# State-space scan and table-coded feed-forward on eight cores: index tiles coded once per pair and spread inside SBUF, gate statistics and the exponential of A moved

**Profiler page.** The page is one execution under the profiler, slowest core; times in us unless marked ns, Lnnn a source line. Parts: engine busy times, 40 slices in busy tenths (PEclk is TensorE's granted clock), DMA queues, the critical chain, the costliest instruction groups (busy, mean ns, idle before and its releaser), DMA issues. The chain is left out here.

```text
span 229.0 us, 3880 instructions; the slowest of 8 cores (219.8 to 229.0 us)
## 1 busy us (share of the span) xinstructions
PE 202.2 (88%) x1456; PEld 114.1 (50%) x1456; DVE 196.7 (86%) x325; ACT 166.7 (73%) x271; POOL 99.2 (43%) x58
## 2 busy tenths in 40 slices
PE   6999499984999889999799996998793699999994
PEld 2443134642655345455355563554351388777761
DVE  0698349999799699998999999989969999999953
ACT  2066547985497988998979999879559568988230
POOL 0300004378729827857785589547450120222100
PEclk9999956998899999999999999999798899999999
DMA  6567350336496974897779979999200000000002
GB/s 119 120 163 252 142 183 4 92 93 195 83 214 196 255 186 128 238 261 225 200 165 222 240 172 236 220 216 196 92 3 0 1 0 3 1 0 3 0 0 92
DMA packets 13554, 29.83 MB, mean 130 GB/s; under 512 B 4416, under 2 KB 4800, under 8 KB 13536
## 3 DMA queue, kind: packets, MB, share of 16 engines
q1 hardware_dynamic: 8592, 21.93, 31.0%
q0 software_dynamic: 2016, 7.47, 17.9%
q10 hardware_dynamic: 2928, 0.19, 1.0%
HBM read 22.87 MB, written 0.56 MB: 102 GB/s over the span
## 5 line engine op out<-in xcount | busy, mean ns | idle before, releaser
L865 PE MATMUL bank<-plane,table 128*64 128x512 fp8e4 (+1 forms) x896 | 103.8, 391 | 4.9 <-DVE plane L641 4.9
L325 POOL TENSOR_TENSOR h<-du,b_rows 128x2048 f32<-128x2048 f32 x15 | 69.2, 4613 | 41.1 <-DVE plane L641 29.2
L707 DVE TENSOR_TENSOR_SCAN h<-bank,h 128x512 f32<-128x512 f32 x64 | 74.1, 1206 | 7.2 <-ACT bank L428 7.1
L865 PEld LDWEIGHTS bank<-plane,table 128*64 128x64 f16 x896 | 52.7, 114 | 50.8 <-issue 11.8
L641 DVE TENSOR_SCALAR plane<-idx_s,side_mask 128x1024 uint16<-128x1024 uint16 (+1 forms) x112 | 51.0, 522 | 0.9 <-ACT idx_s L419 0.7
L428 ACT ACTIVATE bank<-delta,neg_a 128x512 f32<-128x512 f32 x64 | 41.8, 692 | 0.1
L412 ACT CAST w_gu<-bank 128x512 f16<-128x512 f32 (+1 forms) x44 | 24.5, 585 | 13.1 <-PE bank L865 12.9
L419 ACT ACTIVATE idx_s<-idx_in 128x1024 uint16<-128x1024 int32 (+1 forms) x28 | 29.5, 1054 | 1.6 <-DMA idx_in<-in_idx_dn 0.9
L985 PE MATMUL bank<-xt_hi,w_gu 128*128 128x256 f16 (+1 forms) x176 | 29.9, 273 | 0.6 <-ACT xt_hi L563 0.5
L940 PE MATMUL bank<-consts,h 128*128 128x128 f32 x128 | 20.3, 286 | 7.4 <-DVE h L707 6.8
L530 ACT ACTIVATE pair<-bit,lut_s,lut_d 128x512 f32<-128x512 int16 x35 | 25.5, 804 | 0.0
(11 more groups left out here) (108 smaller groups left out, 167.9 us busy)
## 6 DMA issues: line engine op xcount, KB each, us to landing
idx_in<-in_idx_gu SPq DMA_DIRECT2D x20, 512.0 KB, 4.7
b_rows<-b_scratch SPq DMA_DIRECT2D x7, 512.0 KB, 5.5
acc_d<-y_part POOLq DMA_DIRECT2D x7, 512.0 KB, 6.5
z_t<-y_part POOLq DMA_DIRECT2D x6, 512.0 KB, 5.9
idx_in<-in_idx_dn SPq DMA_DIRECT2D x12, 256.0 KB, 5.7
xg_sb<-in_x_gate SPq DMA_DIRECT2D x1, 1024.0 KB, 13.7
idx_in<-in_idx_gu SPq DMA_DIRECT2D x2, 384.0 KB, 5.2
idx_d<-in_idx_dn POOLq DMA_DIRECT2D x1, 640.0 KB, 6.8
```

The costliest lines, as they stand in the source:

```text
L325: pool.tensor_tensor(h[:, n % HSLOTS], du[:], b_rows[:, g % 2, n % GRP:n % GRP + 1, :].to_broadcast([P, ET, L]), ALU.mult).then_inc(S["db_ ...
L707: dve.tensor_tensor_scan(h[:, n % HSLOTS, et, :], decay_bank(n, et)[:], h[:, n % HSLOTS, et, :], 0.0, ALU.mult, ALU.add).then_inc(S["scan_ ...
L865: m = pe.matmul(bank[DEC_BANK[k % 3]][side * HALF:(side + 1) * HALF, 0:w] .rearrange("p (c n) -> p c n", c=cuts), table[:, b * PLANES + q, ...
```

**Old kernel.**

| what | value |
|---|---|
| median of 3 runs | 228.42 us (227.04 to 229.67) |
| profiled execution | 230.82 us, span of its slowest core 229.0 us, the cores 219.8 to 229.0 us |
| TensorE busy | 202.2 us (88%) |
| VectorE busy | 196.7 us (86%) |
| ScalarE busy | 166.7 us (73%) |
| GpSimd busy | 99.2 us (43%) |
| granted TensorE clock, mean of the cores | 0.95 to 0.97 |
| DMA, over the span | 29.83 MB, 130 GB/s |

**Computes.**

```python
# layer 1: selective scan over 512 tokens, 512 channels (DI), 16 states (DS)
u = silu(conv1d(in_proj_w @ ctx) + conv_b)
dt_lo, Bm, Cm = split(x_proj_w @ u)
delta = softplus(dt_proj_w @ dt_lo + dt_proj_b)
A = -exp(A_log)
state = state * exp(delta * A) + (delta * u) * Bm      # per token
y = sum_n state_n * Cm_n + D * u
x = x + swap(y * silu(layernorm(x)))                   # the gate: layernorm, then silu
# layer 2: feed-forward whose weights are lut[idx], lut of 16 numbers
gate, up = hx @ lut[gate_idx].T, hx @ lut[up_idx].T    # hx = layernorm(x), idx (1376, 512) int32
x = x + (silu(gate) * up) @ lut[down_idx].T            # idx (512, 1376) int32
```

**Patch.** The index tiles go in pairs. Each of a pair's tiles is loaded once, to one half of the partitions (`load_pair`); one activation codes both (`cast(p)`, 14 instead of 28, into the new tile `code`); four DMAs inside SBUF spread the codes so that each tile again stands on both halves (`spread`, into an `idx_s` of twice the size); and `planes` waits for the spread of its tile. ScalarE codes pair p after the copies of tile 2p-3. The statistics of the gate's layer norm move on VectorE from behind the scans of state 0 to the front, ahead of `du`, and `norm_gate` on GpSimd from behind state 1's product to before it. `exp(A_log)` moves on ScalarE behind the four softplus and the table load that follows them, and GpSimd's negation of it comes after `norm_gate`.

```diff
-            idx_s = sb("idx_s", [P, 2, KG * P], U16, stack=decoding)
+            code = sb("code", [P, KG * P], U16, stack=decoding)
+            idx_s = sb("idx_s", [P, 2, 2, KG * P], U16, stack=decoding)
...
+        def pair_count(p):
+            return 32 * (p // 2 + 1)
+
+        def code_after(s):
+            return [(s + 3) // 2] if s % 2 == 1 and s + 3 < NS else []
...
         def _(sp):
-            def load_idx(s):
...
+            def load_pair(p):
+                if p >= 2:
+                    sp.wait_ge(S["idx_cast"], p - 1)
+                for t in range(2):
+                    s = 2 * p + t
+                    dst = idx_in[t * HALF:(t + 1) * HALF, p % 2, 0:width(s)]
+                    if s < NH:
+                        src = idx_gu[0:HALF, gu_col(s):gu_col(s) + width(s)]
...
+                    sp.dma_start(dst, src).then_inc(idx_loaded[p % 2], 16)
+
+            def spread(p):
+                w = width(2 * p)
+                sp.wait_ge(S["idx_cast"], p + 1)
+                if p >= 2:
+                    sp.wait_ge(S["planes_ready"], PLANES * 2 * (p - 1))
+                for t in range(2):
                     for side in range(2):
...
+                        sp.dma_start(idx_s[side * HALF:(side + 1) * HALF, p % 2, t, 0:w],
+                                     code[t * HALF:(t + 1) * HALF, 0:w]).then_inc(code_spread[p % 2][t], 16)
...
-            load_idx(0)
-            load_idx(1)
+            load_pair(0)
+            load_pair(1)
             sp.dma_start(xg_sb[:], x_gate.rearrange("(s p) h -> p s h", p=P)).then_inc(S["xg_loaded"], 16)
-            load_idx(2)
-            load_idx(3)
+            for p in range(2):
+                spread(p)
+                load_pair(p + 2)
...
         def _(pool):
...
-            pool.wait_ge(S["setup_act"], 1)
-            pool.tensor_scalar(neg_a[:], neg_a[:], -1.0, 1.0, ALU.mult, ALU.mult).then_inc(S["nega_ready"], 1)
...
+            norm_gate()
+            pool.wait_ge(S["setup_act"], 1)
+            pool.tensor_scalar(neg_a[:], neg_a[:], -1.0, 1.0, ALU.mult, ALU.mult).then_inc(S["nega_ready"], 1)
+
             for n in range(1, DS):
...
-                if n == GATING - 1:
-                    norm_gate()
...
         def _(act):
...
-            def cast(s):
-                act.wait_ge(idx_loaded[s % 2], idx_count(s))
-                if s >= 2:
-                    act.wait_ge(S["planes_ready"], (s - 1) * PLANES)
-                w = width(s)
-                act.activation(idx_s[:, s % 2, 0:w], idx_in[:, s % 2, 0:w], ACT.Exp, scale=LN2)\
+            def cast(p):
+                w = width(2 * p)
+                act.wait_ge(idx_loaded[p % 2], pair_count(p))
+                if p >= 1:
+                    for t in range(2):
+                        act.wait_ge(code_spread[(p - 1) % 2][t], pair_count(p - 1))
+                act.activation(code[:, 0:w], idx_in[:, p % 2, 0:w], ACT.Exp, scale=LN2)\
                     .then_inc(S["idx_cast"], 1)
...
-                if i == 2:
-                    cast(1)
+            cast(1)
             act.wait_ge(S["vec_loaded"], 48)
-            act.activation(neg_a[:], neg_a[:], ACT.Exp).then_inc(S["setup_act"], 1)
             act.preload_act_table_set("softplus")
...
             act.preload_act_table_set("exp_and_others")
+            act.activation(neg_a[:], neg_a[:], ACT.Exp).then_inc(S["setup_act"], 1)
...
                         copy_units(s)
-                        if s + 2 < NS:
-                            cast(s + 2)
+                        for p in code_after(s):
+                            cast(p)
...
         def _(dve):
...
             def planes(s, first=0, end=PLANES):
                 w = width(s)
-                dve.wait_ge(S["idx_cast"], s + 1)
+                dve.wait_ge(code_spread[s // 2 % 2][s % 2], pair_count(s // 2))
...
             planes(1)
 
-            def gate_stats():
-                dve.wait_ge(S["xg_loaded"], 16)
-                for st in range(ST):
-                    dve.bn_stats(stats[:, st, :], xg_sb[:, st, :]).then_inc(S["zstat"], 1)
...
+            dve.wait_ge(S["xg_loaded"], 16)
+            for st in range(ST):
+                dve.bn_stats(stats[:, st, :], xg_sb[:, st, :]).then_inc(S["zstat"], 1)
...
             dve.wait_ge(S["halves_ready"], 1)
             for et in range(ET):
...
                 scans(n)
                 for s in range(SCAN_STEPS[n], SCAN_STEPS[n + 1]):
                     planes(s)
-                if n == 0:
-                    gate_stats()
```

More of the change, by code:

```diff
@@ L199, in mamba_ffn @@
         idx_loaded = [sem(f"idx_loaded{i}") for i in range(2)]
+        code_spread = [[sem(f"code_spread{i}{t}") for t in range(2)] for i in range(2)]
         in_loaded = [sem(f"in_loaded{k}") for k in range(KM)]
@@ L229, in early @@
             return max(0, SCAN_STEPS[n + 1] - SCAN_STEPS[n] - 1)
-        def idx_count(s):
-            return sum(16 if t < NH else 32 for t in range(s % 2, s + 1, 2))
+        def pair_count(p):
+            return 32 * (p // 2 + 1)
+        def code_after(s):
+            return [(s + 3) // 2] if s % 2 == 1 and s + 3 < NS else []
         def decay_bank(n, et):
@@ L239, in _ @@
         def _(sp):
-            def load_idx(s):
-                if s >= 2:
-                    sp.wait_ge(S["idx_cast"], s - 1)
-                if s < NH:
-                    w = width(s)
[L245 to L248, removed]
+            def load_pair(p):
[6 more added lines that the diff above has]
+                        src = idx_gu[0:HALF, gu_col(s):gu_col(s) + width(s)]
+                    else:
+                        j = s - NH
+                        dst = dst.rearrange("p (a h) -> p a h", a=2)
+                        src = idx_dn[:, j * HID:(j + 1) * HID].rearrange("(a p) h -> p a h", a=2)
+                    sp.dma_start(dst, src).then_inc(idx_loaded[p % 2], 16)
[5 more added lines that the diff above has]
+                for t in range(2):
                     for side in range(2):
-                        sp.dma_start(idx_in[side * HALF:(side + 1) * HALF, s % 2, :].rearrange("p (a h) -> p a h", a=2),
-                                     idx_dn[:, j * HID:(j + 1) * HID].rearrange("(a p) h -> p a h", a=2))\
-                            .then_inc(idx_loaded[s % 2], 16)
+                        sp.dma_start(idx_s[side * HALF:(side + 1) * HALF, p % 2, t, 0:w],
+                                     code[t * HALF:(t + 1) * HALF, 0:w]).then_inc(code_spread[p % 2][t], 16)
             for k in range(KM):
@@ L270, in _, with load_b @@
             sp.wait_ge(S["xp_ready"], ET)
-            for g in range(NGRP):
+            sp.dma_start(b_rows[:, 0, 0], b_d[0, :].partition_broadcast(P)).then_inc(S["b_first"], 16)
+            sp.dma_start(b_rows[:, 0, 1], b_d[1, :].partition_broadcast(P)).then_inc(b_loaded[0], 16)
+            def load_b(g):
                 if g >= 2:
-                    for s in range(SCAN_STEPS[(g - 2) * GRP], SCAN_STEPS[(g - 1) * GRP]):
-                        if s + 2 < NS:
-                            load_idx(s + 2)
                     sp.wait_ge(S["db_done"], (g - 1) * GRP - 1)
[L277 to L285, removed]
+                sp.dma_start(b_rows[:, g % 2], b_d[g * GRP:(g + 1) * GRP, :].partition_broadcast(P))\
+                    .then_inc(b_loaded[g % 2], 16)
+            load_b(1)
+            for n in range(DS):
+                for s in range(SCAN_STEPS[n] if n else 1, SCAN_STEPS[n + 1]):
+                    for p in code_after(s):
+                        spread(p)
+                        if p + 2 < NS // 2:
+                            load_pair(p + 2)
+                if n % GRP == 0 and n // GRP + 2 < NGRP:
+                    load_b(n // GRP + 2)
+            sp.wait_ge(S["idx_cast"], NS // 2)
             sp.dma_start(out_sb[:], x_own.rearrange("(c p) h -> p c h", p=P)).then_inc(S["x_loaded"], 16)
@@ L490, in _ @@
             decay(DEC_RING)
-            cast(2)
             for tt in range(TT):
@@ L515, in _ @@
                         copy_units(1)
-                        cast(3)
+                        for p in code_after(1):
+                            cast(p)
                     weigh(n)
@@ L640, in planes @@
                     by = SHIFTS[q]
-                    dve.tensor_scalar(plane[:, s % 2, q, 0:w], idx_s[:, s % 2, 0:w], abs(by), side_mask[:, 0:1],
+                    dve.tensor_scalar(plane[:, s % 2, q, 0:w], idx_s[:, s // 2 % 2, s % 2, 0:w], abs(by), side_mask[:, 0:1],
                                       ALU.logical_shift_left if by > 0 else ALU.logical_shift_right,
@@ L673, in _ @@
             planes(1)
-            def gate_stats():
-                dve.wait_ge(S["xg_loaded"], 16)
-                for st in range(ST):
-                    dve.bn_stats(stats[:, st, :], xg_sb[:, st, :]).then_inc(S["zstat"], 1)
[L679 to L685, removed]
+            dve.wait_ge(S["xg_loaded"], 16)
+            for st in range(ST):
```

(8 more changed lines are left out.)

**Estimate beforehand.** VectorE was taken to set the pace through the states, with ScalarE and TensorE close behind. 228.4 - 2 (codings) - 6 (start of states) + 2 (front) = 222.4 us, with 216.5 to 229 us in eight cases of ten.

**After the run.** Change in run time: +3.4%.

The changed kernel is slower: 235.92 us, median of 4 runs (234.74 to 237.71), beside 228.71 us for the kernel before; the ratio is 1.034, with a 95% interval of 1.023 to 1.045. The ratios leave out runs in a slower state (the cores of one die slower at a lower clock, or the run over 1.5% above the kernel's fastest), here one of the changed kernel's four (235.36 us). The forecast was 222.4 us.

A forecast was written before the change was run, and what follows sets the result against it.

The forecast's parts named there:

- the gain at the start of the states: State 0 to 2: statistics off VectorE, about 3 us; GpSimd's product under scans instead of colliding with eight planes, another 3.
- the gain from fewer codings on ScalarE: States: halved codings save only what scans wait for ScalarE, at most 7.1 us, partly hidden behind TensorE; counted 2 us.
- the loss in the front: Front: first spread behind gate's input, last convolution product about 4 us later, mostly covered by ScalarE's wait; 2 us left.
- The moved exponential: Front, ScalarE: moving the exponential of A is worth nothing either way, a few tenths.
- late spreads that make the planes wait: States: spreads have most of a state's length to land, so few waits for them were expected.
- The strongest rival that I named: States: spreads behind B's rows land late, planes wait 0.7 us per state, 10 in all, 232 us; chance of slower 0.14.

The follow-up runs named there:

- the two moves alone: Kernel before with gate statistics and norm moved to the front and A's exponential behind the softplus, index tiles as they were: 225.74 us, ratio 0.982.

**Why the prediction was wrong.**

The prediction forecast 222.4 us, a gain, and the kernel took 235.9 us against 228.7, a loss of 3.4%. Of its three terms the gain at the start of the states (6 us) was sized about right, the gain from fewer codings on ScalarE (2 us) was not to be seen, and the loss in the front (2 us) was far too small. A fourth term, what late rows of B cost in the states, was missing.

**The main cause.** The spreads (the small DMAs that copy the codes to both halves of the partitions), and the loads that go with them, share SyncE's one queue with everything else, and stand in a bad order there: the first spread behind the gate's 1 MB input, B's store and first rows behind index pairs, and in the states B's rows behind each state's spreads and loads. In the states SyncE also waits in that order: a spread waits for its coding, and B's rows are not issued meanwhile (3.7 us at one such place). With these three orders mended and all else as changed, the kernel took 226.4 us instead of 235.9 (0.982 of before instead of 1.034). The first two made the front longer: mending the first brought the ratio to 1.018, mending the second too brought it to 1.006. The third made GpSimd's product late: it then ran beside VectorE's planes and no longer under the scans, and mending it brought the ratio from 1.006 to 0.982, with the planes going from 54.3 to 48.2 us and the states from 136.8 to 130.6.

**The start of the states: held, and was slightly under-sized.** I forecast 6 us from taking the gate's statistics off VectorE at state 0 and from ending the collision of state 2's product with eight planes. From the first scan to the end of state 2's scans it took 26.8 us before and 19.4 after, that is 7.4 us less. With the gate's norm in the front as the only change, the kernel took 224.1 us against 230.4.

**The front: the step that failed.** The prediction saw that the first spread stands behind the gate's input and that the last convolution product would come about 4 us late. It then held most of that delay for covered, "since ScalarE stands until 25.27 us for the load of A's logarithms", and put the loss at 2 us. That wait was read on the slowest core alone, and it is there on none of the other seven; that core's first scan was at 37.6 us, against 33.3 in the mean. On core 0 before, ScalarE copied the product for B, C and dt at 25.30 us and had waited only 0.85 us for TensorE, so there was nothing there to hide in. The second coding, which may not overwrite the code tile until it is spread, and which holds up ScalarE's table load, was left out; it waited 4.84 us on core 0, though there it held the copy up no longer than the late convolution product did. B's rows behind more transfers were seen and counted as a part of the 2 us, but on core 0 the step from B's store to its first rows alone went from 1.59 to 3.84 us. Measured, the first scan came 7.0 us later (mean of eight cores): 3.4 us of it stood at the copy of the product (24.7 to 28.1 us), so nothing was covered, and 3.6 us were added behind it. On five cores VectorE waited 2.2 to 3.3 us of that for B's rows. On the other three, the slowest among them, the softplus came 1.71 us apart instead of 0.86, with TensorE at a granted clock of 0.50 (1.2 GHz); B's rows had landed 0.1 to 1.0 us before they were needed there. The prediction had nothing of the clock.

**The moved exponential: missed.** "Worth nothing either way" looked at ScalarE, where the exponential of A is 0.26 us. Its negation now stands behind the gate's norm on GpSimd, which is slowed by VectorE's work beside it (4.92 us against 2.18 for the norm's last four instructions). With the two moves alone the first scan is at 36.4 us, and with the exponential and negation put back at 33.3. In the changed kernel, with its late rows of B, most of this hid behind the other delays: its first decay waits 0.9 us on core 0.

**The states: the wrong quantity.** I looked for late spreads that make the planes wait, and forecast few such waits. That held, with 3.1 us of them behind the front on the slowest core. What was late was B, the rows that GpSimd multiplies into the next state's input, and the planes did not wait for it but became slow: eight planes beside a late product took 7.57 us instead of 3.24. The strongest rival that I named, late spreads for which the planes wait 0.7 us per state, gave 232 us; its direction was right, its time 4 us short, and its mechanism was not the main one: the planes waited 2.2 us for spreads behind the front in the mean.

**ScalarE's codings: a small gain that did not show at first.** I counted 2 us. In the changed kernel it cannot be seen under the losses. With the queue mended, the states took 130.6 us, against 134.4 with the moves alone and the old index tiles, so up to 3.8 us may come from the index tiles. That is not isolated: the two kernels also differ in where B's rows stand, and the old index tiles were not run with B's rows first. Of the 3.8 us 0.7 go to a later first scan (37.1 us against 36.4), and the slowest cores do not show the rest: 226.4 us and 225.7 us are not told apart.

By the Trainium skill, page "DMA: Bandwidth & Descriptors", section "Queues, rings and completion order", the descriptors of one issuing engine's queue are consumed in ring order on each DMA engine. The trace agrees: on core 0 of the changed kernel the planes got the spread issued at 19.15 us only at 26.1 us, a microsecond after the 1 MB issued at 11.6 us had landed, and the first planes of all cores were in time (21.2 us in the mean) once the spread was issued ahead of it.

**What to carry to other kernels.**

A transfer put between two engines that used to hand over directly inherits everything ahead of it in its queue; list that queue in order, with bytes and with the waits of the engine that issues it, and place the transfers that something waits for ahead of prefetches. When a load's issue slips, look not only at who waits for it but at what its consumer then runs beside: here products waited 4 to 7 us for B's rows and the price was paid by an instruction of another engine that never used them. And read a slack on several cores: the wait that was to hide the delay existed on one of eight.

**What was not expected of the hardware.**

- The same four GpSimd instructions of the norm took 2.18 us beside scans and 4.92 us beside VectorE's f32 products with two SBUF inputs. The page "SBUF — State Buffer" of the Trainium skill (section "SBUF: two separate sides") counts VectorE instructions with two SBUF inputs among those that contend with GpSimd, and the trace agrees.
- The DMA engines' share says little on whether a transfer is late. SyncE's queue moved the same 21.93 MB in every kernel. On the slowest core it took 31.0% of the span before and 36.9% with the two moves alone (8592 packets in both), 35.5% in the changed kernel and 38.8% in the fastest one with spreads (10800 packets in both). The share does not follow the time: the kernel of 225.7 us has 36.9%, and the slowest of all, 245.7 us with the index tiles alone, has 36.7%.
